# A graph-attention and mixture-of-experts kernel: the first steps of its finishing stage reordered

## The diff under test

The loads of the finishing stage are shared out anew: SyncE's queue has `W_out` and then the rows of tiles 0 and 1, ScalarE's queue has the bias vectors and the broadcast rows. TensorE's turning of `W_out` waits for that load alone. VectorE works out the denominators and its constants before it copies the turned blocks, and closes tile 0's heads before it splits the bias. The product that adds the bias to a tile comes after the four products with `W_out` instead of ahead of them, and in tile 0 alone it waits for the parts. The wait for the shared weights moves to their first use. The lines `...` stand for lines unchanged, or moved with their text unchanged.

```diff
 @block.sync
     sp.dma_start(wo, a["W_out"]...).then_inc(w_in, 16)
-    for name, to in row.items():
-        sp.dma_start(to[:], a[name].partition_broadcast(P)).then_inc(w_in, 16)
-    sp.dma_start(bhT[:], a["bias_h"].rearrange("h o -> o h")).then_inc(w_in, 16)
-    sp.dma_start(brow[:], a["b_out"].rearrange("(a o) -> a o", a=1)).then_inc(w_in, 16)
-    sp.dma_start(bs1[:], a["bs1"].partition_broadcast(P)).then_inc(w_in, 16)
+    for t in range(2):
+        sp.dma_start(xp[:, t].rearrange("p h o -> p (h o)"), xp_d[t * P:(t + 1) * P, :]).then_inc(xp_in[t], 16)
...
     def load(t):
+        if t < 2:
+            return
 @block.vector
     nc.vector.memset(ones3[:], 1.0).then_inc(b_ready, 1)
-    dve.wait_ge(w_in, 16 * LOADS)
-    for k in range(KD):
-        dve.wait_ge(wT_turned, k + 1)
-        nc.vector.tensor_copy(woT[:, k], psT[:, k % 2]).then_inc(wT_ready, 1)
     nc.vector.tensor_scalar(rsum[:], ...).then_inc(sums_ready, 1)
...
     nc.vector.reciprocal(rsum[:], rsum[:]).then_inc(sums_ready, 1)
     dve.wait_ge(sums_ready, 3 + H)
-    dve.wait_ge(b_summed, 1)
-    nc.vector.tensor_tensor(brow[:], psX[0:1, 0], brow[:], ALU.add).then_inc(b_split, 1)
-    for i in range(3):
-        ...
     dve.wait_ge(gz, 8)
     link(nc.vector.tensor_copy(iota8f[:], iota8[:]))
...
-    dve.wait_ge(br_in, 32)
+    for k in range(KD):
+        dve.wait_ge(wT_turned, k + 1)
+        nc.vector.tensor_copy(woT[:, k], psT[:, k % 2]).then_inc(wT_ready, 1)
+    def split_bias(t):
+        if t:
+            return
+        dve.wait_ge(bias_in, 32)
+        dve.wait_ge(b_summed, 1)
+        nc.vector.tensor_tensor(brow[:], psX[0:1, 0], brow[:], ALU.add).then_inc(b_split, 1)
+        for i in range(3):
+            ...
+        dve.wait_ge(rows_in, 64)
+        dve.wait_ge(br_in, 32)
-    steps([(5, bias_up), (3, stats_out), (0, heads), (2, add_beta), ...])
+    steps([(5, bias_up), (3, stats_out), (0, heads), (0, split_bias), (2, add_beta), ...])
 @block.tensor
-    pe.wait_ge(w_in, 16 * LOADS)
+    pe.wait_ge(w_in, 16)
     for k in range(KD):                      # turns W_out
         ...
     pe.wait_ge(wT_ready, KD)
+    pe.wait_ge(bias_in, 32)
     for k in range(KD):
         last = nc.tensor.matmul(psX[0:1, 0], bhT[:, k:k + 1], woT[:, k], start=(k == 0), stop=(k == KD - 1))
     last.then_inc(b_summed, 1)
     pe.wait_ge(b_ready, 1)
-    pe.wait_ge(b_in, 16)
-    pe.wait_ge(ws_in, 64)
     def project(t):
         ...
-        nc.tensor.matmul(psY[:, t % 2], ones3[:], bparts[:], start=True, stop=False)
         for k in range(KD):
-            last = nc.tensor.matmul(psY[:, t % 2], rT[:, t % 2, k * P:(k + 1) * P], woT[:, k], start=False, stop=(k == KD - 1))
-        last.then_inc(y_summed, 1)
+            nc.tensor.matmul(psY[:, t % 2], rT[:, t % 2, k * P:(k + 1) * P], woT[:, k], start=(k == 0), stop=False)
+        if t == 0:
+            pe.wait_ge(b_in, 16)
+        nc.tensor.matmul(psY[:, t % 2], ones3[:], bparts[:], start=False, stop=True).then_inc(y_summed, 1)
     def up(t):
         ...
+        else:
+            pe.wait_ge(ws_in, 64)
 @block.scalar
-    act.wait_ge(b_split, 6)
-    act.dma_start(bparts[:], bpart[:]).then_inc(b_in, 16)
+    act.dma_start(bhT[:], a["bias_h"].rearrange("h o -> o h")).then_inc(bias_in, 16)
+    act.dma_start(brow[:], a["b_out"].rearrange("(a o) -> a o", a=1)).then_inc(bias_in, 16)
+    for name, to in row.items():
+        act.dma_start(to[:], a[name].partition_broadcast(P)).then_inc(rows_in, 16)
+    act.dma_start(bs1[:], a["bs1"].partition_broadcast(P)).then_inc(rows_in, 16)
     act.wait_ge(sums_ready, 3 + H)
+    def send_bias(t):
+        if t == 0:
+            act.wait_ge(b_split, 6)
+            act.dma_start(bparts[:], bpart[:]).then_inc(b_in, 16)
-    steps([(1, copy_heads), (5 + SH, copy_hidden), ...])
+    steps([(1, copy_heads), (1, send_bias), (5 + SH, copy_hidden), ...])
```

More of the change, by code:

```diff
@@ L1093, in finish_nodes @@
                 psS = ps(c, "psSF", [P, 1, D])
+                rows_in, bias_in = sem("rows_inF"), sem("bias_inF")
                 w_in, wT_turned, wT_ready, sums_ready, ws_in = sem("w_inF"), sem("wT_turned"), sem("wT_ready"), sem("sums_ready"), sem("ws_in")
@@ L1108, in finish_nodes @@
                                                                                  sem("totals_summed"), sem("batch_done"))
-                LOADS = 7
                 assert sum(BATCHES) == NT
@@ L1272, in _ @@
                             link(nc.vector.memset(first_row[:, b:b + 1], float(NE * NT * P - 1 + b * REGION * P)))
-                        dve.wait_ge(br_in, 32)
+                        for k in range(KD):
[8 more added lines that the diff above has]
+                            for i in range(3):
+                                dve.wait_ge(b_split, 2 * i + 1)
+                                nc.vector.tensor_copy(bpart[:, i], brow[:]).then_inc(b_split, 1)
+                                dve.wait_ge(b_split, 2 * i + 2)
+                                if i < 2:
+                                    nc.vector.tensor_tensor(brow[:], brow[:], bpart[:, i], ALU.subtract).then_inc(b_split, 1)
+                            dve.wait_ge(rows_in, 64)
+                            dve.wait_ge(br_in, 32)
                         def heads(t):
@@ L1380, in place @@
                             dve.wait_ge(idx_ready, k + 1)
-                        steps([(5, bias_up), (3, stats_out), (0, heads), (2, add_beta), (3, residual), (6, choose), (6 + SH, add_shared), (7, place)])
+                        steps([(5, bias_up), (3, stats_out), (0, heads), (0, split_bias), (2, add_beta), (3, residual), (6, choose), (6 + SH, add_shared), (7, place)])
                         dve.wait_ge(totals_summed, 1)
@@ L1548, in normalise @@
                             act.dma_start(xl_d[t * P:(t + 1) * P, :], xl[:, t % 3]).then_inc(xl_stored[t % 3], 16)
-                        steps([(1, copy_heads), (5 + SH, copy_hidden), (4, copy_rows), (5, gelu), (6, exp), (0, scale_heads), (3, normalise)])
+                        steps([(1, copy_heads), (1, send_bias), (5 + SH, copy_hidden), (4, copy_rows), (5, gelu), (6, exp), (0, scale_heads), (3, normalise)])
                         for i in range(3):
```

## What the kernel has to compute

```python
h = concat_heads(segment_sum(alpha * xp[src], dst)) + bias_h     # sums of a stage before
y = h @ W_out.T + b_out
x1 = x + layernorm(y) * gamma + beta
x2 = layernorm(x1)
shared = gelu(x2 @ Ws1 + bs1) @ Ws2 + bs2
logits = x2 @ [Wr_sp, Wr_fq] + [br_sp, br_fq]                    # top-1 of 8, twice
out = x1 + shared + expert_sp(x2) + expert_fq(x2)
```

## The kernel as it stood

| what | value |
|---|---|
| median of 3 executions | 2895.94 us (2895.91 to 2902.8) |
| the profiled execution's own time | 2888.48 us |
| its span on the one core | 2886.8 us |
| TensorE busy | 2440.1 us, 85% of the span |
| VectorE busy | 1886.0 us, 65% |
| GpSimd busy | 1617.2 us, 56% |
| ScalarE busy | 1311.5 us, 45% |
| first load of the finishing stage issued | at 1887.07 us |
| products with the turned `W_out` | first at 1918.1 us, last at 2365.8 us |

### One profiled run, no edit

One profiled execution on the slowest core, in us unless ns is written; L12 is line 12 of the kernel. 1 busy time (PEld: TensorE's weight loads), 2 busy tenths in 40 slices (PEclk: granted clock), 3 DMA queues, 4 the chain that ended last, 5 costly groups with the idle time before them and its releaser, 6 DMA issues. The chain is left out here.

```text
span 2886.8 us, 64672 instructions
## 1 busy us (share of the span) xinstructions
PE 2440.1 (85%) x16588; PEld 1975.0 (68%) x16589; DVE 1886.0 (65%) x4502; ACT 1311.5 (45%) x3101; POOL 1617.2 (56%) x1670
## 2 busy tenths in 40 slices
PE   3957887779888888888888888869999984999998
PEld 3947777734478888888888888835555543777776
DVE  4646767793498778777777777748777764333332
ACT  1326666501355555555555555524444432444444
POOL 2325666521167777777777777711343435666665
PEclk9999999989989999999999999979999997999999
DMA  4846667547367777777777777744455523976775
GB/s 128 223 123 202 214 202 220 165 103 159 112 185 203 202 205 203 204 200 203 201 200 202 203 202 202 203 129 149 123 148 131 145 75 99 220 153 114 128 133 99
DMA packets 312509, 484.59 MB, mean 168 GB/s; under 512 B 147807, under 2 KB 162191, under 8 KB 312386
## 3 DMA queue, kind: packets, MB, share of 16 engines
q0 software_dynamic: 107280, 287.55, 39.3%
q1 hardware_dynamic: 174784, 156.08, 20.4%
q10 hardware_dynamic: 30342, 39.70, 3.9%
HBM read 404.31 MB, written 83.31 MB: 169 GB/s over the span
## 5 line engine op out<-in xcount | busy, mean ns | idle before, releaser
L910 POOL DMA_INDIRECT g<-xp_d,ix x832 | 826.4, 993 | 263.9 <-issue 208.3
L1009 PE MATMUL psO<-g,wh 128*128 x5568 | 715.4, 279 | 0.0
L1009 PEld LDWEIGHTS psO<-g,wh 128*128 128x128 f32 x5568 | 679.6, 196 | 0.0
L1005 PE MATMUL psO<-first,onehot 128*128 128x137 f32 x1856 | 322.2, 297 | 158.8 <-ACT first L984 156.6
L984 ACT ACTIVATE first<-g,first 128x128 f32 x928 | 319.1, 391 | 280.6 <-SPq L891 274.1
L980 ACT ACTIVATE wh<-onehot,first 128x128 f32<-128x128 f32 x928 | 316.7, 388 | 217.3 <-DVE onehot L941 114.7
L1005 PEld LDWEIGHTS psO<-first,onehot 128*128 128x128 f32 x1856 | 256.6, 196 | 194.5 <-ACT first L984 185.8
L944 DVE TENSOR_TENSOR wh<-onehot,first 128x512 f32<-128x512 f32 x464 | 321.5, 693 | 48.2
L606 PE MATMUL psV<-t,loT 128*128 128x196 bf16 x2088 | 264.2, 259 | 82.5 <-DVE acc L578 64.4
L961 DVE TENSOR_TENSOR acc<-acc,psO 128x265 f32 x464 | 197.3, 425 | 171.0 <-PE psO L1009 156.1
L541 POOL DMA_INDIRECT gs<-as_d,ixC x232 | 221.7, 956 | 150.0 <-DMA ixC<-srcE 88.6
(11 more groups left out here) (272 smaller groups left out, 3634.8 us busy)
## 6 DMA issues: line engine op xcount, KB each, us to landing
x10E<-dlb_d SPq DMA_DIRECT2D x58, 512.0 KB
lob<-lob_d SPq DMA_DIRECT2D x58, 384.0 KB
hib<-hib_d SPq DMA_DIRECT2D x58, 384.0 KB
g<-xp_d,ix POOLq DMA_INDIRECT x832, 3.7
xT_d<-xT ACTq DMA_DIRECT2D x49, 256.0 KB, 4.9
x10E<-xT_d POOLq DMA_DIRECT2D x49, 256.0 KB
xp_d<-x10E ACTq DMA_DIRECT2D x49, 256.0 KB
xpF<-xp_d SPq DMA_DIRECT2D x49, 256.0 KB
```

The lines of the kernel that those rows point to most:

```text
L910: pool.indirect_dma_start(g[:, s, k].rearrange("p h o -> p (h o)"), None, xp_d, bass.IndirectOffsetOnAxis(ap=ix[:, s, k:k + 1], axis=0)).t ...
L1005: nc.tensor.matmul(psO[:, s % 4, 0, 0:HD + 9], onehot[:, w, k], first[:, w, k], start=(k == 0), stop=(k == UT - 1))
L1009: last = nc.tensor.matmul(psO[:, s % 4, bank, at:at + HD], wh[:, w, k, h - 1], g[:, bass.ds(slot_of, 1), k, h].rearrange("p a o -> p (a o) ...
```

## Timing with the edit

Run time stayed within half a per cent, down by 0.44%.

The changed kernel took 2880.05 us (median of 6 executions, 2874.46 to 2887.26), the kernel before, run beside it, 2895.93 us. The ratio is 0.9956 with a 95% interval of 0.9936 to 0.9975, which is 7 to 19 us. In a later series the changed kernel took 2876.81 us against 2887.4, a ratio of 0.9964 (0.9951 to 0.9977), which is 10.4 us (6.6 to 14.1).

A forecast was written before the change was run, and what follows sets the result against it. Latency was taken to bound the head: 2 us off the wait for W_out and a shorter serial order start tile 0's products at about 1911.3, 6.8 us earlier, reaching the end whole: 2889 us, range 2883 to 2895.

The forecast's parts named there:

- the shorter serial chain ahead of the first tile: From the first load to tile 0's products with W_out: these begin at about 1911.3 instead of 1918.14, 6.8 us earlier.
- The likeliest case: Whole kernel: its time stays within 0.3% of the kernel before, chance 0.65.
- the case that was given 0.28: Whole kernel: faster by over 0.3%, which would need 8.7 us, more than the sum of the terms; chance 0.28.
- The step that failed: The 49 tiles behind the head: the change leaves their pipeline alone, so the head's gain reaches the end as it is.
- The strongest way to the other side: Pipeline: bias product last delays each tile's sum some 0.3 us, 15 us over 49 tiles, time 2904 us; slower: 0.07.
- The wait for `W_out`: Start of turning W_out: some 3 us earlier possible on its own wait, 2 us taken for shared engines, 1893.4 not 1895.39.
- The bias products: Head, after turning: they follow 4.7 us after it begins (1898.1), and VectorE's first add 5.5 us later (1903.6).
- The new order: First add (1903.6) to tile 0's products: split ends 1907.1, tile 1's heads take 1.1 us, then 2.9 us to about 1911.3.
- The reading of the path: Head: sums, constants, tile 0's heads and the bias parts' transfer go under other work; the split stays ahead of tile 1.

## Afterwards

### Why the prediction was right in direction and too small

The main cause of the gain is the one that was forecast, the shorter serial chain ahead of the first tile. With the bias product put back to the front of every tile but the first, so that little but the chain differs from the kernel before, the kernel was 6.6 us faster (3.2 to 10.4), and its first statistics came 28.63 us after the first load instead of 36.17. The prediction's 6.8 us for the chain is close to these 7.5, though they hide 0.6 us, as the bias products ran longer at the lower clock in that trace (6.03 us instead of 5.43); without that they are 8.1. Yet the whole change gave 12.7 us by the ratio 0.9956 (7 to 19), and 10.4 us (6.6 to 14.1) when it ran again in a later series. The forecast of 2889 us was 6.9 us under the 2895.94 of then. The measured median of 2880.05 lies below the range of 2883 to 2895; the ratio times 2895.94, 2883.2, lies 0.2 us inside its edge, which is luck. The likeliest case, at 0.65, was a change of less than 0.3%. What came by the ratios, 0.44% and 0.36% faster, is the case that was given 0.28, though the interval of either ratio reaches under 0.3%.

**The step that failed** is "the 49 tiles behind it run as a pipeline that the change leaves alone". The change moved one product in every tile, and the pipeline gave another 3.4 us. From the first to the last tile's statistics it took 450.4 to 451.0 us in the three traces with the bias product first (mean 450.78) and 445.8 to 448.5 in the four with it last (mean 447.41). Inside the batches of eight tiles nothing moved, 8.59 or 8.60 us a tile in all seven. Most of the difference, 3.1 us, is at five batch ends, where TensorE stands idle for 5 us and its granted clock falls to 0.50 in that time or as the work comes back. With the product first the low level lasted 6.8 us or more at 15 of 15 such ends. With it last it lasted 3.4 us at 10 of 20, and 6.8 at the others. These ends are not independent: two of the three kernels with the product first repeat each other's five intervals to 0.02 us. Moving the product alone, with everything else as before, gave 448.45 us and ends of 15.99 us in the mean, against 16.52 before.

**The strongest way to the other side**, a bias product at the end that delays each tile by 0.3 us, did not come. TensorE is busy through all of the 60.41 us of seven tiles in either order, and the same products took the same time in either order at the full clock.

**The wait for `W_out`** was taken at 2 us and measured 2.4. With the new loads alone turning began 5.87 us after the first load, not 8.32, and first statistics came 2.4 us earlier. That the broadcast rows on a second queue still share the engines with the other loads was right too, as far as a run shows it. When TensorE waited again for the bias and broadcast loads as well, but on two queues and beside the rows of tiles 0 and 1, it was let go at 10.00 us. The Trainium skill's page "DMA: Bandwidth & Descriptors", section "Queues, rings and completion order", says that the queues of SyncE and ScalarE run on the same 16 engines, each taking the queues in turn. This trace agrees in that the second queue did not bring the broadcasts in sooner (10.00 us against 8.32).

**The bias products** were left at the 5.5 us that they and the way to VectorE's first add took before. That term is one draw out of several: it was 3.70 us in both traces of the changed kernel and 3.70 to 6.14 in the others. The first pair of traces shows 3.59 us for the products after, which looked like a gain from starting sooner. It is not one. With the same program ahead of them they took 6.03 us in one execution and 3.59 and 3.60 in two, and with the old start 5.43 in one and 3.59 in another. The Trainium skill's page "TensorE: Matmul & The Clock Gate", section "Part 1: The HAM clock gate", says that the granted clock has two levels, 1.2 and 2.4 GHz, and that the number of slow products at a kernel's start varies from run to run of one kernel. The traces here agree for the start of a stage, by 2.4 us.

**The new order** was taken at 4.8 us from VectorE's first add to tile 0's products with `W_out` and gave 5.6: 12.49 us before, 6.90 or 6.91 in the changed kernel's two traces and in the two of it with one thing put back. Added up, the prediction's own terms give 1911.1 us for the start of these products and not 1911.3, so 0.2 of the missing 0.8 are a slip in its sum. The rest is the way from tile 1's scaling to the products, left at 2.9 us: it took 2.23 after, as the bias product no longer stands in it. With that product's move alone, 12.49 fell to 11.81. To the first statistics the order gave 5.4 to 5.7 in the changed kernel and with the product first again (17.59 us before, 11.92 to 12.22). The reading of the path was right: the split still stands ahead of tile 1's heads, 3.5 us before and after, and ScalarE waits 3.56 us for them. Off the path went VectorE's constants (1.8 us, from 1909.14 to 1910.96 before) and one tile's heads, scaling and turning, 3.03 us between two tiles' scalings before (1912.20 to 1915.23).

The terms that more than one trace bears out, 2.4, 5.6 and 3.4, make 11.4 us, inside both intervals. What stays open is why the low clock ends sooner with the product last. That the product's place does it rests on three traces against four and on its move alone; in the time of the whole kernel its move alone, 0.9991 (0.998 to 1.0002), does not show it. That the clock merely fell at another moment does not explain it: where it fell within 0.4 us ahead of the returning work it stayed low for 6.8 us with the product first (7 of 7), and on both sides of these moments, from 0.66 us ahead to 0.28 us behind, for 3.4 us with it last (10 of 10). At the first batch end the products with `W_out` began 2.34 us after the work came back with the product last and 3.01 us with it first; whether that is the reason was not tried.

### What to carry to other kernels

Read a kernel's single steps ahead of a pipeline as a chain. What comes off it is gained once, and here it reached the end in full within the noise (7.5 us off the chain, 6.6 off the kernel, 3.2 to 10.4). Sharing the loads out over a second queue bought an early start only where the consumer waited for its own load and not for the last one.

The change in the order of equal work on a saturated engine cost nothing inside the steady stretch here. It still moved what happened at the interruptions, so look at the intervals between tiles one by one, not at their mean.

Before a clock difference between two traces is put into the sum, look for the same program in a third.

### What the runs showed of the hardware that was not expected

At the first batch end of the kernel before, TensorE's granted clock stayed at 1.00 through the 4.60 us of idle time from 2011.70 to 2016.30 and fell to 0.50 just ahead of the work, which came back at 2016.74; TensorE was then busy for 6.57 of the 6.83 us at the low clock. It was back at 1.00 within the same chain of products. At other ends the clock fell earlier in the same 5 us of idle time, up to 3.0 us ahead of the work. The low stretches at the batch ends came in lengths of about 3.4, 6.8 and, once, 10.2 us (2074.04 to 2084.28 with the product first again). In some kernels the long intervals at the batch ends repeat in a cycle. With the product first they were 17.00, 15.85, 16.97, 15.84 and 16.96 us in the kernel before, and within 0.02 us of these with the new loads alone. With it last they were 15.23, 16.65 and 15.57 in turn in the changed kernel and in the one with the new order and the old wait, to 0.04 us. The first two ends of the changed kernel's second trace (16.82 and 15.75) and the five of the kernel with the product first again (16.76, 17.43, 16.06, 17.08, 15.89) do not fit these cycles.
